# An eight-expert layer on Trainium2: the routing weight moved behind the down product, and b1 added in another place

## The chip, the cores and the metric

The kernel runs on the 8 cores of one Trainium2 chip, all with the same program and each with its own 1024 tokens. Cores 0 to 3 are on one die, 4 to 7 on the other; they don't communicate. The metric is the device time of the slowest core, in microseconds.

A core has TensorE (PE, matrix products into PSUM), VectorE (DVE), ScalarE (ACT), GpSimd (POOL, which works on SBUF only) and SyncE (SP), here the queue that issues most DMAs. Each works through its own list in order and waits on semaphores. A wait at the head of a list holds everything behind it.

## The reference, cut to what matters

```
x = x + gnn(layernorm(x))                     # attention in chunks with a mask; residual and layer norm inside
h0 = layernorm(x)                             # [1024, 128]
logits = h0 @ Wg + bg + bias                  # 8 experts
combine = top-2 of logits, softmax over the two, 0 elsewhere     # [1024, 8]
h  = relu(einsum('td,edh->teh', h0, W1) + b1) # each token through all 8 experts, 256 hidden
y  = einsum('teh,ehd->ted', h, W2) + b2
x  = x + einsum('ted,te->td', y, combine)
```

The routing weight `combine` multiplies y, and so it may be put on the hidden values before the down product, or on the product after it. `combine` is never negative. b2 and the residual x are added once per token half as a "base": x transposed, plus b2 times the routing weights.

## The kernel before, in words

Tokens are in two halves of 512 (`NQ = 2`, `QC = 512`), features on the partitions. After the attention stage (to about 103 us in the profile) comes the expert stage: 16 steps n, of which 0 to 7 are the eight experts on the first token half, 8 to 15 the same experts on the second. Values are float32, split into an upper part that TensorE's float32r takes as it is and a lower part (the rest), so that a product is three matmuls: upper by upper, upper by lower, lower by upper.

A step n goes through these functions:

- `up` (PE, L598): 6 matmuls, two 128-row chunks k of the hidden layer, into `sc[n % 2]`, a PSUM pair. It waits for the relus of step n - 2.
- `relu` (ACT, L782): relu of both chunks with b1 as the bias, PSUM to `act_r` in SBUF.
- `weighted` (DVE, L1070): `act_r` times the routing weight spread over 128 partitions, to `act_m`. For experts 0 and 1 the weight is made by TensorE in PSUM (`spread_weight`, L611, with the constant `pick`); for the other six it comes by DMA: `comb_rows` to DRAM (L283), and then back, one row broadcast to 128 partitions each (`spread`, L288).
- `upper_hidden` (ACT, L790): the upper part, `act_m` to `hid_hi`.
- `lower_hidden`: the lower part, `act_m - hid_hi`, by POOL (L425) for chunk 0 and for chunk 1 in some steps, by VectorE (L1078) for chunk 1 in step 3 and from 6 on.
- `down` (PE, L631, L634): 6 matmuls that add onto `pden`. All eight experts of a token half add into this one bank, on top of the base (L622, L625).
- `copy_y` (ACT, L796) copies `pden` to SBUF in halves, and SP writes it out.

TensorE's written order has up(n + 1) ahead of down(n - 2).

The second token half is made ready inside the first eight steps, by pieces put by hand between them: `out_project(1)` (PE, L516), `residual(1)` (DVE, L897), `stats2` (L904, L908), `centre` (L915), `norm2` (L926), `stats3`, `norm3` (L935), `turn_x2` (PE, L523, the transpose), `copy_x2` (ACT, L725, L726), `gates` (PE, L530), `choose` (twelve small steps of VectorE for the top-2, L960 to L989, with one exp by ACT after the fifth), `turn_comb` (PE, L536) and `copy_comb` (ACT, L734, L737). ScalarE also gives the two rstd values (`rstd_of`, L669, L671). In VectorE's list `stats2(1)` stands in step 0, `centre`, `norm2` and `stats3` in step 1, `norm3` in step 2, `choose` in steps 4 and 5.

## Time and profile before

| what | value |
|---|---|
| median of 3 runs | 172.99 us (171.57 to 177.8) |
| the profiled execution | 172.17 us |
| its span, slowest core (core 4) | 170.3 us, mean granted clock 0.909 |
| spans of the eight cores | 164.6 to 170.3 us |
| PE busy, share of the span | 138.4 us (81%) |
| DVE | 124.7 us (73%) |
| ACT | 105.0 us (62%) |
| POOL | 81.5 us (48%) |
| PE busy in 103.5 to 137 us (33.5 long), granted clock | 28.12 us, 0.85 |
| PE busy in 137 to 171 us (34.0 long), granted clock | 30.10 us, 0.99 |

Times in the profile are from the first instruction of the core. "Busy" is a sum of instruction lengths, and for PE these overlap, so a full PE isn't a PE at its peak. The granted clock is TensorE's: 1.00 is 2.4 GHz, 0.50 is 1.2 GHz. In a timeline, "x4" means that four instructions are merged, and the bracket names how long the engine had been idle before and what released it.

### The profile page before, as it was taken

The numbers are of one execution on the slowest core, as the hardware profiler recorded it, in microseconds if no ns is written. First come the engines' busy times: TensorE is split into PE (matmuls) and PEld (weight loads), VectorE is DVE, ScalarE is ACT, GpSimd is POOL, SyncE is SP. The second block draws the span as 40 slices with busy tenths as digits, with TensorE's granted clock in tenths as the row PEclk, the third lists the DMA queues.
The fourth block names the chain that finished last, engine by engine and source line by source line (L and its number), as shares of the span: only waits on it lengthen the run. The fifth ranks groups of instructions, "written<-read, shape, count | busy, mean of one in ns | idle before, by whom it ended". The sixth has DMA issues, their size and how long they took to land. (4 is left out here: it accounts for less than half of the span.)

```text
span 170.3 us, 2089 instructions; the slowest of 8 cores (164.6 to 170.3 us)
## 1 busy us (share of the span) xinstructions
PE 138.4 (81%) x646; PEld 75.2 (44%) x646; DVE 124.7 (73%) x212; ACT 105.0 (62%) x171; POOL 81.5 (48%) x83
## 2 busy tenths in 40 slices
PE   6439968499977999757956879799199999999992
PEld 6425625122222222312211226578078776778760
DVE  0257796399998885965455639599977985899991
ACT  3123635678859788337727695583664878768751
POOL 7101999000599435150199423266539535244670
PEclk9965999969999999996597899999855999999999
DMA  4699973969600000000000000039200008500001
GB/s 114 131 297 340 331 257 123 243 188 212 220 5 2 4 0 0 0 2 0 0 0 4 0 0 0 5 35 259 80 2 0 0 4 235 195 5 0 0 0 62
DMA packets 6554, 14.28 MB, mean 84 GB/s; under 512 B 752, under 2 KB 1408, under 8 KB 6416
## 3 DMA queue, kind: packets, MB, share of 16 engines
q1 hardware_dynamic: 6256, 13.68, 27.4%
q10 hardware_dynamic: 288, 0.48, 1.5%
q8 instruction: 5, 0.08, 0.3%
q14 instruction: 5, 0.04, 0.1%
HBM read 12.55 MB, written 1.61 MB: 83 GB/s over the span
## 5 line engine op out<-in xcount | busy, mean ns | idle before, releaser
L696 ACT ACTIVATE probs<-clipped 128x1024 f32<-128x1024 f32 x32 | 33.7, 1054 | 26.4 <-DVE clipped L877 26.3
L425 POOL TENSOR_TENSOR hid_lo<-weighted,hid_hi 128x512 fp32r<-128x512 f32 x21 | 29.4, 1413 | 25.3 <-ACT hid_hi L790 25.3
L877 DVE SCALAR_TENSOR_TENSOR clipped<-scores,adj 128x1024 f32<-128x1024 f32 x32 | 38.1, 1214 | 0.3 <-PE scores L480 0.3
L335 POOL TENSOR_TENSOR ctxs<-ctxs,part_ctx 128x512 f32<-128x512 f32 x14 | 17.9, 1278 | 29.4 <-DVE part_ctx L892 29.4
L480 PE MATMUL scores<-stack_q,stack_k 128*128 128x512 f32 x64 | 25.4, 481 | 7.6 <-DVE clipped L877 7.1
L480 PEld LDWEIGHTS scores<-stack_q,stack_k 128*128 128x128 f32 x64 | 10.4, 203 | 35.8 <-DVE clipped L877 20.6
L492 PE MATMUL pden<-probs,ones 128*32 128x512 f32 x128 | 18.8, 659 | 8.1 <-ACT lnden L703 5.2
L782 ACT ACTIVATE relu<-scores,consts 128x512 f32<-128x512 f32 x32 | 20.2, 684 | 7.2 <-PE scores L598 7.1
L504 PE MATMUL pctx<-probs,v 128*32 128x512 f32 x128 | 18.8, 662 | 0.0
L790 ACT ACTIVATE hid_hi<-weighted 128x512 fp32r<-128x512 f32 x32 | 18.4, 632 | 0.1
L892 DVE TENSOR_TENSOR part_ctx<-pctx,rden 128x512 f32<-128x512 f32 x14 | 9.6, 686 | 9.8 <-issue 7.4
L1070 DVE TENSOR_TENSOR weighted<-relu,spread 128x512 f32<-128x512 f32 x24 | 16.3, 727 | 0.2 <-ACT relu L782 0.2
L1078 DVE TENSOR_TENSOR hid_lo<-weighted,hid_hi 128x512 fp32r<-128x512 f32 x11 | 14.0, 1283 | 2.1 <-ACT hid_hi L790 2.0
L598 PE MATMUL scores<-x_hi,w_hi 128*128 128x512 f32 x32 | 13.5, 423 | 0.0
L598 PE MATMUL scores<-x_lo,w_hi 128*128 128x512 f32 x32 | 13.1, 410 | 0.0
L598 PE MATMUL scores<-x_hi,w_lo 128*128 128x512 f32 x32 | 13.1, 410 | 0.0
L631 PE MATMUL pden<-hid_hi,w_hi 128*128 128x512 f32 x32 | 11.5, 442 | 0.0
L634 PE MATMUL pden<-hid_lo,w_hi 128*128 128x512 f32 x32 | 11.1, 420 | 0.1
L340 POOL TENSOR_SCALAR w_hi<-w_raw 128x512 fp32r<-128x512 f32 x8 | 5.8, 730 | 10.2 <-DMA w_raw<-in_w 10.2
L342 POOL TENSOR_TENSOR w_lo<-w_raw,w_hi 128x512 fp32r<-128x512 f32 x8 | 10.3, 1284 | 0.7
L631 PE MATMUL pden<-hid_hi,w_lo 128*128 128x512 f32 x32 | 10.6, 413 | 0.0
L709 ACT ACTIVATE rden<-lnden 128x512 f32<-128x512 f32 x16 | 9.9, 618 | 0.0
(147 smaller groups left out, 199.8 us busy)
## 6 DMA issues: line engine op xcount, KB each, us to landing
adj<-in_adj SPq DMA_DIRECT2D x8, 512.0 KB, 13.8
spread<-comb_rows_dram SPq DMA_DIRECT2D x12, 256.0 KB, 4.9
w_raw<-in_w SPq DMA_DIRECT2D x1, 1024.0 KB, 13.7
stack_k<-qk_parts SPq DMA_DIRECT2D x4, 256.0 KB, 4.1
stack_q<-qk_parts SPq DMA_DIRECT2D x4, 256.0 KB, 5.5
w_raw<-in_w SPq DMA_DIRECT2D x4, 256.0 KB, 7.3
xall<-in_x SPq DMA_DIRECT2D x2, 256.0 KB, 6.1
out_dram<-lnden SPq DMA_DIRECT2D x4, 128.0 KB, 1.8
```

Of the source, the lines that this page charges most:

```text
L335: pool.tensor_tensor(ctxs[qc][:, :], ctxs[qc][:, :], part_ctx[g % 2][:, :], ALU.add).then_inc(s_add, 1)
L425: pool.tensor_tensor(hid[n % HIDS][1][:, k, :], act_m[n % HIDS][:, k, :], hid[n % HIDS][0][:, k, :].bitcast(F32), ALU.subtract).then_inc(( ...
L480: q = pe.matmul(sc[pair][:, i, :], stack[1][:, h, P * k:P * (k + 1)], stack[0][:, h, QC * qc:QC * (qc + 1)], start=True, stop=True)
L492: q = pe.matmul(pden[DH * h:DH * (h + 1), :], ones[:, :], probs[g % 3][:, h, :], start=True, stop=True)
L504: q = pe.matmul(pctx[g % 2][DH * h:DH * (h + 1), :], v[:, k, DH * h:DH * (h + 1)], probs[g % 3][:, h, :], start=True, stop=True)
L598: q = pe.matmul(sc[n % 2][:, k, :], w[:, e, cols], x[:, :], start=(at == 0), stop=(at == 2))
L631: pe.matmul(pden[:, :], w[:, e, P * k:P * (k + 1)], hi[:, k, :], start=False, stop=False)
L696: act.activation(probs[g % 3][:, heads, :], clipped[g % 2][:, heads, :], ACT.Exp, scale=CLIP / HALF)\
L782: act.activation(act_r[n % 2][:, k, :], sc[n % 2][:, k, :], ACT.Relu, bias=b1[:, e * HC + k:e * HC + k + 1]).then_inc(s_relu, 1)
L790: act.activation(hid[n % HIDS][0][:, k, :], act_m[n % HIDS][:, k, :], ACT.Copy).then_inc(s_hh, 1)
L877: dve.scalar_tensor_tensor(out=clipped[g % 2][:, heads, :], in0=sc[pair][:, :, :], scalar=-HALF, in1=bound[:, qc, k, :].unsqueeze(1).to_br ...
L1070: dve.tensor_tensor(act_m[n % HIDS][:, k, :], act_r[n % 2][:, k, :], weight, ALU.mult)\
```

## The change

The routing weight leaves the hidden values and multiplies the product of `down`. Each step's down product now goes to a bank of its own (`pctx[n % 2]`); VectorE multiplies it by the spread weight into one of four buffers (`weigh_y`), and POOL adds that onto an accumulator in SBUF (`add_y`). The accumulator starts as the base, which TensorE makes in `pden` and ScalarE copies (`copy_base`). The last step is weighed and added by VectorE in two halves. All eight weights come by DMA; `spread_weight` and `pick` are gone.

The relu now gives the upper part directly (`upper_hidden`), and VectorE makes the lower part as max(bank, 0) minus the upper part. So the bank must hold the value with b1 in it. In steps 0 to 7 TensorE adds b1 by a matmul of 16 rows (`b1_both`, `sel`); in steps 8 to 15 ScalarE runs two relus with a bias per chunk, one to the upper part and one back into the bank. The bank is free after the lower part, not after the relu.

The written orders change as well: `turn_comb(0)` is ahead of up(1), up(n + 1) is ahead of down(n) (not of down(n - 2)), and in VectorE's list the pieces for the second half stand one or two steps later, behind `weigh_y` of their step. `b1_raw` and `b2_raw` lie in memory that `x2` and `x2s` use later, so `copy_x2(0)` waits for the split of b2.

```diff
@@ SP
             sp.dma_start(b2_raw[:, :], t["b2"]).then_inc(s_b2, 16)
+            sp.dma_start(b1_raw[:, :], t["b1"]).then_inc(s_b1, 16)
...
-                for e in range(SPREAD_PE, E):
+                for e in range(E):
                     if c == 1:
-                        sp.wait_ge(s_m, HC * (e + 1))
+                        sp.wait_ge(s_yw, e + 1)
...
@@ POOL
-            def pick_rows():
...
+            def bias_parts():
+                pool.wait_ge(s_b1, 16)
+                pool.tensor_scalar(b1_hi[:, :], b1_raw[:, :], 1.0, 0.0, ALU.mult, ALU.add).then_inc(s_b1p, 1)
...
+                pool.tensor_tensor(b1_cut[:, :], b1_hi[:, :].bitcast(F32), minus_low[:, :].to_broadcast([2 * E, HID]),
+                                   ALU.mult).then_inc(s_b1p, 1)
...
+                pool.tensor_tensor(b1_both[:, :], b1_raw[:, :], b1_cut[:, :], ALU.add).then_inc(s_b1p, 1)
...
+                pool.tensor_tensor(sel[:, :], ident[0:2 * E, 0:E], ident[0:2 * E, E:2 * E], ALU.add).then_inc(s_sel, 1)
...
-            def lower_hidden(n, k):
...
+            def add_y(n):
+                c = n // E
+                pool.wait_ge(s_acc_in, c + 1)
+                pool.wait_ge(s_yw, n + 1)
+                if n > 0:
+                    pool.wait_ge(s_acc, n)
+                pool.tensor_tensor(acc[c][:, :], acc[c][:, :], yw[n % YWS][:, :], ALU.add).then_inc(s_acc, 1)
+            for n in range(last_expert):
+                if n == 5:
                     lower_x2()
+                add_y(n)
@@ PE
-                if n >= 2:
-                    pe.wait_ge(s_relu, HC * (n - 1))
...
+                    if n >= 2:
+                        pe.wait_ge(s_hl, HC * (n - 2) + k + 1)
+                    bank = sc[n % 2][:, k, :]
+                    if n < BIAS_BY_PE:
+                        pe.matmul(bank, b1_both[:, cols], sel[:, e:e + 1].to_broadcast([2 * E, QC]), start=True, stop=False)
+                    pe.matmul(bank, w_hi[:, e, cols], hi[:, :], start=(n >= BIAS_BY_PE), stop=False)
+                    pe.matmul(bank, w_lo[:, e, cols], hi[:, :], start=False, stop=False)
+                    pe.matmul(bank, w_hi[:, e, cols], lo[:, :], start=False, stop=True).then_inc(s_up, 1)
...
             def down(n):
+                if n < 2:
+                    pe.wait_ge(s_pc, G - 1 + n)
+                else:
+                    pe.wait_ge(s_yw, n - 1)
+                out = pctx[n % 2][:, :]
                 pe.wait_ge(s_hh, HC * (n + 1))
...
             up(0)
+            turn_comb(0)
             up(1)
-            turn_comb(0)
             out_project(1)
...
-            up(2)
-            for n in range(NQ * E + 2):
+            for n in range(NQ * E):
                 if n == 1:
-                    up(3)
-                if 3 <= n < last_expert:
+                    base(0)
+                if n + 1 < NQ * E and n >= 1:
                     up(n + 1)
+                if n == 5:
+                    gates(1)
+                if n == 7:
+                    turn_comb(1)
+                down(n)
                 if n == 4:
                     turn_x2(1)
+                if n == 8:
+                    base(1)
@@ ACT
+                if c == 0:
+                    act.wait_ge(s_wp, 18)
...
+            def upper_hidden(n, k):
+                act.wait_ge(s_up, HC * n + k + 1)
+                if n >= HIDS and k == 0:
+                    act.wait_ge(s_dn, n - HIDS + 1)
+                bank, upper = sc[n % 2][:, k, :], hid[n % HIDS][0][:, k, :]
+                if n < BIAS_BY_PE:
+                    act.activation(upper, bank, ACT.Relu).then_inc(s_hh, 1)
+                else:
+                    e = n % E
+                    bias = b1[:, e * HC + k:e * HC + k + 1]
+                    act.activation(upper, bank, ACT.Relu, bias=bias).then_inc(s_hh, 1)
+                    act.activation(bank, bank, ACT.Relu, bias=bias).then_inc(s_relu, 1)
...
+            upper_hidden(0, 0)
+            upper_hidden(0, 1)
+            copy_comb(0)
+            for n in range(1, NQ * E):
+                if n == 2:
+                    copy_base(0)
+                if n == 9:
+                    copy_base(1)
                 for k in range(HC):
+                    upper_hidden(n, k)
+                if n == 2:
                     rstd_of(mv2[:, :, :], rstd2[:, :], s_mv2, 2, s_eps2, s_r2)
+                if n == 3:
                     rstd_of(mv3[:, :, :], rstd3[:, :], s_mv3, 2, s_eps3, s_r3)
                 if n == 5:
+                    copy_x2(1)
+                if n == 6:
                     exp_difference(1)
+                if n == 7:
+                    copy_comb(1)
@@ DVE
+            def lower_hidden(n, k):
+                dve.wait_ge(s_hh, HC * n + k + 1)
+                if n >= BIAS_BY_PE:
+                    dve.wait_ge(s_relu, HC * (n - BIAS_BY_PE) + k + 1)
+                upper, lower = hid[n % HIDS]
+                dve.scalar_tensor_tensor(out=lower[:, k, :], in0=sc[n % 2][:, k, :], scalar=0.0,
+                                         in1=upper[:, k, :].bitcast(F32), op0=ALU.max, op1=ALU.subtract)\
+                    .then_inc(s_hl, 1)
+            def weigh_y(n, cols, last):
                 c, e = divmod(n, E)
+                dve.wait_ge(s_sp[e], 16 * (c + 1))
+                dve.wait_ge(s_dn, n + 1)
...
+                q = dve.tensor_tensor(yw[n % YWS][:, cols], pctx[n % 2][:, cols], spread[:, e, cols], ALU.mult)
...
             for n in range(NQ * E + 1):
                 if n <= last_expert:
                     for k in range(HC):
-                        weighted(n, k)
-                if n - 1 in LOWER_BY_DVE:
-                    lower_hidden(n - 1)
+                        lower_hidden(n, k)
+                if 1 <= n <= last_expert:
+                    weigh_y(n - 1, slice(0, QC), True)
                 if n == 0:
+                    residual(1)
+                if n == 1:
                     stats2(1)
-                if n == 1:
+                if n == 2:
                     centre(1)
                     norm2(1)
+                if n == 3:
                     stats3(1)
-                if n == 2:
+                if n == 4:
                     norm3(1)
-                if n == 4:
+                if n == 6:
                     for step in range(BEFORE_EXP):
                         choose(1, step)
-                if n == 5:
+                if n == 7:
                     for step in range(BEFORE_EXP, TOP_STEPS):
                         choose(1, step)
+            for half in range(2):
+                cols = slice(QC // 2 * half, QC // 2 * (half + 1))
+                weigh_y(last_expert, cols, half == 1)
+                dve.wait_ge(s_acc, last_expert + half)
+                dve.wait_ge((s_yh, s_yw)[half], (1, NQ * E)[half])
+                dve.tensor_tensor(acc[1][:, cols], acc[1][:, cols], yw[last_expert % YWS][:, cols], ALU.add)\
+                    .then_inc(s_acc, 1)
```

## Rows read from the trace of the kernel before

**Rows 1.** the chain of waits: start us, us, what

```profile
156.53 1.40 PE scores L598 x6
159.33 1.42 PE scores L598 x6
```

**Rows 2.** timeline, top-2 steps: start us, us, engine, line, operation

```profile
102.73 0.18 DVE L960 TENSOR_TENSOR logit<-misc,gate_bias 128x32 f32<-128x32 f32 x1
104.83 0.18 DVE L970 TENSOR_TENSOR chosen<-logit,top 128x32 f32<-128x32 f32 x1
107.61 0.19 DVE L989 TENSOR_TENSOR comb<-comb 128x32 f32<-128x32 f32 x1
136.59 0.62 PE L536 MATMUL misc<-ident,comb 128*40 128x128 f32 x4 [0.29 <-DVE comb L989]
```

**Rows 3.** timeline, a pair of ScalarE in the second half of the tokens

```profile
152.37 1.27 ACT L782 ACTIVATE relu<-scores,consts 128x512 f32<-128x512 f32 x2 [1.60 <-PE scores L598]
```

**Rows 4.** timeline, 103 to 113 us

```profile
103.52 0.50 PE L598 MATMUL scores<-x_hi,w_hi 128*128 128x512 f32 x1
107.86 0.62 PE L536 MATMUL misc<-ident,comb 128*40 128x128 f32 x4 [1.28 <-DVE comb L989]
108.32 1.06 PE L516 MATMUL pden<-consts,ctxs 128*128 128x128 f32 x8
109.13 0.59 ACT L737 ACTIVATE comb_rows<-misc 8x512 f32<-8x512 f32 x1
109.41 0.69 DVE L897 TENSOR_TENSOR res<-pden,xn 128x512 f32<-128x512 f32 x1 [1.60 <-PE pden L516]
110.02 1.28 DVE L1070 TENSOR_TENSOR weighted<-relu,pctx 128x512 f32<-128x512 f32 x2
112.86 0.60 PE L622 MATMUL pden<-ident,xall 128*128 128x128 f32 x4
```

**Rows 5.** groups by line, 103 to 171 us: count, busy, mean, idle

```profile
L335 POOL TENSOR_TENSOR ctxs<-ctxs,part_ctx 128x512 f32<-128x512 f32 x2 | 2.5, 1272 | 4.6 <-DVE part_ctx L892 4.6
L1078 DVE TENSOR_TENSOR hid_lo<-weighted,hid_hi 128x512 fp32r<-128x512 f32 x11 | 14.0, 1283 | 2.1 <-ACT hid_hi L790 2.0
```

**Rows 6.** timeline of the DMA queue of SP

```profile
112.26 3.79 SPq L288 DMA_DIRECT2D spread<-comb_rows_dram  x6
```

**Rows 7.** line 288, its first issue, at 112.26 us

```profile
DMA to landing us min/median/max: 4.1/4.1/4.1
```

**Rows 8.** timeline, VectorE's layer-norm steps of the second token half

```profile
115.10 3.10 DVE L926 SCALAR_TENSOR_TENSOR xall<-res,rstd,xall 128x128 f32<-128x128 f32 x4
118.24 0.88 DVE L904 BATCH_NORM_STATS2 st<-xall 128x6 f32<-128x128 f32 x4
119.15 0.38 DVE L908 BATCH_NORM_AGGREGATE mv<-st 128x2 f32<-128x6 f32 x4
```

**Rows 9.** line 935 on core 0: count, ns min/median/max, starts

```profile
L935 DVE TENSOR_SCALAR x<-xall,mv,rstd x4: 335/822/1317, 119.6 to 122.3; 128x128 f32<-128x128 f32 x4
```

**Rows 10.** timeline, the end

```profile
167.20 0.66 ACT L796 ACTIVATE lnden<-pden 128x256 f32<-128x256 f32 x2 [3.09 <-PE pden L634]
```

**Rows 11.** timeline of VectorE, two bounds in the attention stage

```profile
40.01 0.68 DVE L865 TENSOR_SCALAR adj<-adj 128x1024 f32<-128x1024 int32 x1
47.20 2.44 DVE L865 TENSOR_SCALAR adj<-adj 128x1024 f32<-128x1024 int32 x1
```

**Rows 12.** timeline of core 4, transpose of x2, then of core 7, routing transpose

```profile
123.73 1.12 PE L523 MATMUL misc<-ident,x 128*128 128x128 f32 x4 [3.82 <-DVE x L935]
...
131.25 0.62 PE L536 MATMUL misc<-ident,comb 128*40 128x128 f32 x4 [2.45 <-DVE comb L989]
```

**Rows 13.** windows of core 7, then 4: length, PE busy, clock, DMA

```profile
132.00:134.00 2.00, 2.00 (x8) 0.67 0.01 2
134.00:136.00 2.00, 2.00 (x6) 0.50 0.06 19
...
130.00:132.00 2.00, 2.00 (x6) 0.50 0.00 0
```

More of the change, by code:

```diff
@@ L67, in chunk_of @@
     return g // TB, g % TB
-def done_by(n, by_dve):
-    return sum((m in LOWER_BY_DVE) == by_dve for m in range(n + 1))
 def build(nc, t):
@@ L122, in build @@
         x2s = sb("x2s", [P, QC])
+        b1_raw, b1_cut = (x2[0:2 * E, HC * i:HC * (i + 1), :].rearrange("p n d -> p (n d)") for i in range(2))
+        b1_hi = x2s[0:2 * E, 0:HID].bitcast(F32R)
+        b2_raw = x2s[0:2 * E, HID:HID + D]
         logit = sb("logit", [P, TC, E])
@@ L137, in build @@
         combT = [sb(f"combT{c}", [2 * E, QC], F32R) for c in range(NQ)]
-        pick = sb("pick", [2 * E, E, P], F32R)
-        ysb = lnden
+        yw = [sb(f"y_weighted{i}", [P, QC]) for i in range(YWS - 2)]
+        acc = lnden
         with ExitStack() as attention:
@@ new lines, in base @@
+                for i in range(TC):
+                    pe.matmul(pden[:, P * i:P * (i + 1)], xall[:, TC * c + i, :], ident[:, :], start=(i == 0), stop=False,
+                              is_transpose=True)
+                for last, part in enumerate(b2):
+                    q = pe.matmul(pden[:, :], part[:, :], combT[c][:, :], start=False, stop=(last == 1))
+                q.then_inc(s_base, 1)
+            def down(n):
+                e = n % E
[3 more added lines that the diff above has]
+                    pe.wait_ge(s_yw, n - 1)
@@ L626, in down @@
                 hi, lo = hid[n % HIDS]
                 w_hi, w_lo = w_parts[1]
+                out = pctx[n % 2][:, :]
                 pe.wait_ge(s_hh, HC * (n + 1))
-                for w in (w_hi, w_lo):
+                for at, w in enumerate((w_hi, w_lo)):
                     for k in range(HC):
-                        pe.matmul(pden[:, :], w[:, e, P * k:P * (k + 1)], hi[:, k, :], start=False, stop=False)
+                        pe.matmul(out, w[:, e, P * k:P * (k + 1)], hi[:, k, :], start=(at == 0 and k == 0), stop=False)
@@ L632, in down @@
                 for k in range(HC):
-                    wait_lower(pe, n, k)
-                    q = pe.matmul(pden[:, :], w_hi[:, e, P * k:P * (k + 1)], lo[:, k, :], start=False,
-                                  stop=(e == E - 1 and k == HC - 1))
+                    pe.wait_ge(s_hl, HC * n + k + 1)
+                    q = pe.matmul(out, w_hi[:, e, P * k:P * (k + 1)], lo[:, k, :], start=False, stop=(k == HC - 1))
                 q.then_inc(s_dn, 1)
             up(0)
+            turn_comb(0)
```

183 lines of the change are left out of this document (49 added, 134 removed).

## The prediction

> **What bounds the kernel now.** I read the chain of waits, then the timeline of the slowest core (core 4, span 170.3 us), then the groups by line. All times below are on that core's clock. From about 137 us on the chain is TensorE alone: six up matmuls begin at 156.53 and the next six at 159.33, an expert every 2.80 us, so 12 matmuls at 0.233 [rows 1]. Between 103.5 and 137 the chain runs mostly through VectorE: residual, statistics, normalisation and top-2 of the second half of the tokens. These are links of one chain, whose last is the transposed routing matrix of that half, at 136.59 [rows 2]. So two things count: when that transpose T comes, and how much is left behind it. Before, up(0..7) and down(0..4) are done at T, and 19 expert halves of 1.40 us are left.
>
> The sum is made against the profiled execution (172.17 us, span 170.3); the median of the three runs is 0.82 us above it.
>
> **Prices.** An expert's up is 8 matmuls (1.87 us) in the first half, where b1 is a matmul of its own, and 6 (1.40) in the second; down stays 6. The 16 added matmuls cost 3.7 us of TensorE; the four removed spreads are a matmul each and give back 0.9 and their starts. That the moving operand is one column repeated is not in this trace: between no extra and one more 0.233 each (3.7 in all) I take none, as all matmuls here with 512 columns keep one pace. A ScalarE pass over 128x512 comes every 0.58 us with a bias (two in 1.27) [rows 3]; without one it is 0.59 long [rows 4]. The second half thus needs 4 x 0.58 = 2.3 us of ScalarE per expert, and even at 0.69 each (the bias relu's own length, as a bound for the one written back to PSUM) 2.76, below TensorE's 2.80: no cost. VectorE's new steps (lower half, weighing) each read one PSUM and one SBUF tensor: 0.69 alone, 0.60 in a row (1.28 for two) [rows 4], and three are 1.9 per expert, which fits. POOL's add is 1.27 [rows 5].
>
> **The gain that goes nowhere.** VectorE's own hid_lo steps, two SBUF inputs, took 1.28 us on average [rows 5], near twice the 0.69 of the row above, as POOL worked beside them. They vanish, but they stood in the second half, where TensorE sets 2.80 before and after. Nothing for them.
>
> **First half, step by step.** Up(0) starts at 103.52 as before. The first top-2 is unchanged, the transpose at 107.86 [rows 4]. Up(1) now stands behind it: 108.3 to 110.2, and out_project(1) (1.06) ends at 111.25, not 109.38: **1.9 us late**. VectorE's residual ends at 111.95, lower halves of expert 1 at 113.2. Then weigh_y(0) stands ahead of the statistics in VectorE's queue, and its weight comes through DRAM: rows copied at 109.72, spread issued at 112.26, landed 4.1 later [rows 4, 6, 7], 116.4. **VectorE waits 3.2 us there**; before, experts 0 and 1 had their weights by TensorE. Statistics (0.88 + 0.38) [rows 8] end at 118.3; before they followed the residual and two products only. Behind them in VectorE's queue:
> - lower(2), weigh(1): 120.1. Centre and norm2 are eight small passes, 0.34 each alone, some 0.27 in a row [rows 9], 2.2 us; before, norm2 alone took 3.10 [rows 8] with POOL beside it. I take one wait of 1.2 for POOL's add: 123.4.
> - lower(3), weigh(2), statistics: 126.5. ScalarE's rstd3 stands ahead of upper(4), so that starts at 127.1, though up(4) is done at 122.4. Lower(4) and weigh(3): 129.6. Norm3, 1.1 plus one POOL wait of 1.2: 131.9 (before, the transpose behind it began at 123.73).
> - TensorE idles from 129.5; the transpose of x2 ends 132.6, up(6) 134.5, gates 135.5, down(5) 137.1. Only then weigh(5), 137.75, and only then choose. Its steps 0 to 4 took 2.28 us in the first half of the tokens, 102.73 to 105.01 [rows 2]: 140.1.
> - exp, then upper(7) behind it on ScalarE, lower(7), weigh(6): 142.75. The other seven stood between 105.01 and 107.80 [rows 2], 2.79 less some 0.45 of an attention step among them, 2.3; they end at **T = 145.05, against 136.59: 8.5 us late**.
>
> **Behind T.** Up(0..8) and down(0..6) are done; 16 expert halves are left, not 19, which gives 4.2 us back. The base(1) work of 1.2 (from 112.86) [rows 4] is in both. From T: copies of the weights to T+1.8, four relus 2.4, lower 0.7, last matmul of down(8), base(1) 1.2: T+6.4. Now ScalarE has copy_base(1) ahead of the relus of expert 9: 0.6, relus 2.4, lower 0.7, down(9) ends T+10.45; both stretches are ScalarE's latency, not TensorE's pace, about 1.9 lost together. Up(11), down(10) T+13.25, then four experts of 2.80 and one down: T+25.9. The spreads of the second half (issued about T+3.3) are in time. The end: weigh(14) stands behind lower(15), T+26.25; POOL's add 1.27; then add, weigh, add of 256 columns, 1.3 with their waits (halves of 0.69 plus a start cost): T+28.8. From the last copy (end 167.86 [rows 10]) to the span's end took 2.44: **T+31.3 = 176.3**. That is +6.0 on 170.3.
>
> **Queues moved past.** SP issues one more load (b1, 16 KB) while it is idle, and eight spreads, not six; POOL's pick becomes five small steps. In the attention stage a bound made by VectorE took 2.44, 0.68 the rule, with pick and its followers beside it [rows 11]: what of that 1.8 comes back or goes elsewhere is open, -1.8 to +1.8, and I take 0, as POOL's next pieces fall on the same place.
>
> **The clock.** In the sum TensorE runs at its full 2.4 GHz level. It idles twice: 129.5 to 131.9 and 141.6 to 145.05, 3.4 us. Core 7 idled 2.45 us before its routing transpose, and its granted clock was then 0.67 and 0.50 in two windows of 2 us, 0.50 being the 1.2 GHz level [rows 12, 13]: 2 x 0.33 + 2 x 0.50 = 1.7 us of full-speed work lost. Core 4 still had 0.50 at 130 to 132, after a gap of 3.82 that ended at 123.73 [rows 12, 13]. I take one fall behind T: **+7.7 us in all, 172.99 + 7.7 = 180.7 us**. The Trainium skill, "TensorE: Matmul & The Clock Gate", section "Loop structure matters more than you think", says that a long wait between matmuls sends TensorE cold; by this rule a second gap falls too, which is rival A, and without it the sum would be 179.0. By those rows the trace agrees.
>
> **Rivals.**
> - *A, two falls, the first one long as on core 4.* The work from the x2 transpose to down(5) stands on the chain to T: 0.5 + 1.9 + 0.7 + 1.4 at most doubles to +3.9, so 180.7 + 3.9 = 184.6. For it: this same place was cold before; against: TensorE idles 2.4 there, not 3.82.
> - *B, no port waits.* POOL's adds are one per expert where hid_lo were two. If none meets VectorE's two-input passes, centre/norm2, norm3 and the first top-2 difference lose 1.2 each and the routing product 0.3: -3.9, and no fall: 172.99 + 6.0 - 3.9 = 175.1, **no change**. Against it: the longest of norm3's small passes took 1.32 us, the shortest 0.34 [rows 9], a wait of nearly a POOL instruction. The Trainium skill, "SBUF — State Buffer", section "SBUF: two separate sides", has VectorE and GpSimd share a port pair under an exclusive lock, which a VectorE instruction with two SBUF inputs or in a two-port mode needs; the row agrees, and by this rule B holds only where POOL happens to rest.
> - *C, faster.* The chain of the second half is hidden and TensorE sets the pace from up(1) on: 111.25 + 16 downs and 8 short ups (33.6) + 6 long ups (11.2) + two bases and the small matmuls (4.7) = 160.75, and 5.3 behind it: 166.05, 4.2 below: 168.8 us. It decides if T comes before 135.6; at 139 nothing changes. Against it: the 1.9 and 3.2 us at its root, and four places where VectorE stands behind a down that comes late.
>
> **How the numbers follow.** Forecast as summed, its own range 177 to 184: 0.50. A 0.12. B 0.26, C 0.12. What a measurement here can tell from no change is 2%, so 169.5 to 176.5. Faster is C: 0.11 after its edge; same is B with edges of the others: 0.27; slower 0.62. The range holds the forecast, A and B with the open 1.8 below it: 172.5 to 185; it leaves out C.
>
> **What would show it.** Weigh_y(0) starting near 116.4 with VectorE idle ahead of it; statistics ending near 118; norm3 near 132; T near 145; ScalarE's copy of base(1) waiting for TensorE and then 2.80 per expert to the end; a POOL add between the last lower and the final adds; clock 0.5 somewhere in 130 to 150. Wrong if T lies below 141, if ScalarE's relus in PSUM set more than 2.80, or if up(0..7) take clearly more than 1.87 each at full clock.

## The result

The changed kernel takes 180.86 us (median; 178.96 to 181.94 in four runs). The kernel before, run beside it, took 173.07 (171.57 to 177.8). The ratio is 1.044, with a 95% interval of 1.031 to 1.058: slower, by about 7.7 us. The profiled execution took 181.06 us; its slowest core is core 7, span 179.3, and the spans of the cores go from 173.5 to 179.3. Executions in which the cores of one die show a lower clock, such as the one of 177.8, count in the medians and ranges but not in the ratios.

Three marks order the comparison on every core: t0, the start of the first routing transpose; T, the start of the second; and the end of the span. Means over the eight cores of each profiled execution:

| kernel | t0 | T minus t0 | end minus T | span |
|---|---|---|---|---|
| before | 104.8 | 28.5 (28.40 to 28.74) | 34.3 | 167.6 |
| after | 105.2 | 38.5 (37.74 to 39.31) | 32.3 | 176.0 |
| forecast, core 4 | 107.86 | 37.2, before 28.7 | 33.0, before 33.7 | 178.0, before 170.3 |

So the attention stage in front of t0 hardly moved (0.4 us). The stretch from t0 to T grew by 10.0 us where 8.5 was forecast, and what is behind T shrank by 2.0 where 0.7 was (2.4 from the work, less 1.7 for a fall of the clock). Two errors of opposite sign nearly cancel in the total. The spread has a pattern: in the kernel before, end minus T is 35.2 to 35.3 on cores 2, 6 and 7, whose clock fell behind T, and 33.7 to 33.8 on the five others.

**Profile after: the chain of waits** of core 7, from the routing transpose on. Columns: start us, us, what. The rows answer to [rows 1, 2].

```profile
107.20 0.62 PE misc L534 x4
107.81 0.41 PE scores L599
108.22 0.43 PE scores L600
108.65 0.24 PE scores L601
108.89 0.23 PE scores L602
109.12 0.72 PE scores L599
...
111.42 1.71 PE pden L514 x8
113.12 1.71 PE pctx L630 x4
...
132.53 0.27 DVE x L926
132.84 0.66 PE misc L521 x4
...
139.82 1.32 DVE x L959
...
146.51 0.99 PE misc L534 x4
```

What to see: before, most of this stretch ran through VectorE. Now it is TensorE that works without a pause from t0 to 132.5, and the x2 transpose at 132.84 waited for VectorE's norm3 by 0.27 us only. Inside an up-projection, the matmul of b1 (L599) takes 0.41 and the one behind it (L600) 0.43, the two last 0.23. An expert's up is therefore 2.6 us, not 8 x 0.233 = 1.87. Only behind 138.4 does the chain leave TensorE for the top-2 steps.

**The clock of the windows** of core 7 (length, PE busy, PEld, DVE, ACT, POOL, granted clock, DMA share, GB/s). The clock is the column behind POOL.

```profile
106.00:108.00 2.00, 0.80 (x5) 0.50 (x5) 1.93 (x5) 0.34 (x2) 0.65 (x1) 1.00 0.00 0
108.00:110.00 2.00, 2.00 (x6) 1.00 (x6) 0.34 (x1) 1.62 (x3) 0.00 (x0) 0.76 0.04 8
110.00:112.00 2.00, 2.00 (x7) 1.71 (x8) 0.00 (x0) 0.55 (x1) 0.00 (x0) 0.50 0.13 6
...
114.00:116.00 2.00, 2.00 (x7) 1.51 (x7) 1.05 (x2) 0.00 (x0) 0.00 (x0) 0.53 0.99 192
...
146.00:150.00 4.00, 3.49 (x11) 2.75 (x12) 0.39 (x3) 2.41 (x5) 0.00 (x0) 0.58 0.02 4
```

The clock falls to its 1.2 GHz level within 2.5 us behind t0, and on all eight cores: for 3.4 us on cores 0, 1, 5 and 6, and for 6.8 on cores 2, 3, 4 and 7. T minus t0 is 37.7 to 37.9 on the first four and 39.2 to 39.3 on the others. Ahead of t0 TensorE idles 1.64 us. Before, with up(1) in front of the transpose, it idled 1.28 there [rows 4], and no core's clock fell at that place; all eight fell at the x2 transpose instead, within or right behind 3.8 us of idle time, for 3.4 to 10.2 us.

**Timeline of TensorE** on core 7 (start us, us, engine, line, operation, in brackets the idle time ahead and its releaser):

```profile
105.17 0.40 PE L602 MATMUL scores<-x_lo,w_hi 128*128 128x512 f32 x1
107.20 0.62 PE L534 MATMUL misc<-ident,comb 128*40 128x128 f32 x4 [1.64 <-DVE comb L980]
107.74 0.48 PE L599 MATMUL scores<-sel,b_both 16*128 16x512 f32 x1
```

The fall costs up(1) 1.0 us on this core (3.6 instead of 2.6) and out_project(1) 0.65 (1.71 instead of 1.06); on core 4, where the clock was 0.50 from 106 to 112, the cost was larger. A shorter fall (3.4 us, 0.58 in the last row) came around T on cores 2, 3 and 7, whose end minus T is 32.5 to 32.8; the five others kept 1.00 there and have 31.8 to 32.1.

### The profile page after: what moved, and what is told of

It reads as the page before. It is cut to its first block and busy times, and to the rows that moved or that the text cites. A ratio compares the mean times of both kernels' runs of the same rounds, so it can differ in the third digit from the quotient of the medians.

```text
span 179.3 us, 2107 instructions; the slowest of 8 cores (173.5 to 179.3 us)
## 1 busy us (share of the span) xinstructions
PE 143.0 (80%) x658; PEld 76.2 (43%) x658; DVE 117.1 (65%) x220; ACT 96.2 (54%) x153; POOL 72.1 (40%) x82
## 3 DMA queue, kind: packets, MB, share of 16 engines
q1 hardware_dynamic: 6720, 14.74, 28.5%
## 5 line engine op out<-in xcount | busy, mean ns | idle before, releaser
L690 ACT ACTIVATE probs<-clipped 128x1024 f32<-128x1024 f32 x32 | 33.7, 1054 | 25.6 <-DVE clipped L868 25.4
L426 POOL TENSOR_TENSOR lnden<-lnden,y_weighted 128x512 f32<-128x512 f32 x15 | 19.5, 1301 | 47.6 <-DVE y_weighted L1061 34.1
L1050 DVE SCALAR_TENSOR_TENSOR hid_lo<-scores,hid_hi 128x512 fp32r<-128x512 f32 x32 | 21.5, 687 | 16.2 <-ACT scores L783 11.4
L490 PE MATMUL pden<-probs,ones 128*32 128x512 f32 x128 | 17.6, 616 | 10.2 <-ACT lnden L697 7.3
L600 PE MATMUL scores<-x_hi,w_hi 128*128 128x512 f32 x32 | 14.7, 460 | 0.0
L778 ACT ACTIVATE hid_hi<-scores 128x512 fp32r<-128x512 f32 x16 | 9.3, 594 | 8.2 <-PE scores L602 8.1
L601 PE MATMUL scores<-x_hi,w_lo 128*128 128x512 f32 x32 | 12.8, 400 | 0.0
L1061 DVE TENSOR_TENSOR y_weighted<-pctx,spread 128x512 f32<-128x512 f32 (+1 forms) x17 | 11.1, 651 | 2.3 <-DMA spread<-comb_rows_dram 1.1
L630 PE MATMUL pctx<-hid_hi,w_hi 128*128 128x512 f32 x32 | 11.3, 438 | 0.9 <-ACT hid_hi L782 0.9
L782 ACT ACTIVATE hid_hi<-scores,consts 128x512 fp32r<-128x512 f32 x16 | 11.3, 703 | 1.2 <-PE scores L602 1.1
L633 PE MATMUL pctx<-hid_lo,w_hi 128*128 128x512 f32 x32 | 11.0, 426 | 0.0
L332 POOL TENSOR_TENSOR w_lo<-w_raw,w_hi 128x512 fp32r<-128x512 f32 x8 | 10.6, 1327 | 0.7
L783 ACT ACTIVATE scores<-scores,consts 128x512 f32<-128x512 f32 x16 | 10.8, 678 | 0.0
L630 PE MATMUL pctx<-hid_hi,w_lo 128*128 128x512 f32 x32 | 10.8, 421 | 0.0
L490 PEld LDWEIGHTS pden<-probs,ones 128*32 128x32 f32 x128 | 2.9, 107 | 17.6 <-ACT probs L690 11.0
```

Of the source, the lines that this page charges most:

```text
L426: pool.tensor_tensor(acc[c][:, :], acc[c][:, :], yw[n % YWS][:, :], ALU.add).then_inc(s_acc, 1)
L490: q = pe.matmul(pden[DH * h:DH * (h + 1), :], ones[:, :], probs[g % 3][:, h, :], start=True, stop=True)
L600: pe.matmul(bank, w_hi[:, e, cols], hi[:, :], start=(n >= BIAS_BY_PE), stop=False)
L601: pe.matmul(bank, w_lo[:, e, cols], hi[:, :], start=False, stop=False)
L630: pe.matmul(out, w[:, e, P * k:P * (k + 1)], hi[:, k, :], start=(at == 0 and k == 0), stop=False)
L633: q = pe.matmul(out, w_hi[:, e, P * k:P * (k + 1)], lo[:, k, :], start=False, stop=(k == HC - 1))
```

## The experiments

The kernel before took 172.28, 171.41 and 172.53 us (medians) on the three chips that were used. Ratios are against it. T minus t0 and end minus T are ranges over the cores of each profiled execution.

### Is it b1's matmul, and what about it

**wide_bias.** b1 is left out of the first half: in the place of its matmul stands one over 128 rows, so that eight matmuls of one shape are left.

```diff
-  pe.matmul(bank, b1_both[:, cols], sel[:, e:e + 1].to_broadcast([2 * E, QC]), start=True, stop=False)
+  pe.matmul(bank, w_hi[:, e, cols], hi[:, :], start=True, stop=False)
```

> Left out: b1 in the first eight steps; the bias matmul becomes one more ordinary matmul, 128 rows stationary and the x tile moving, so the count of eight per up stays. In the changed kernel an up with bias took 2.60 us (b1 matmul 0.41, the one behind it 0.43, the other two 0.23), not the 1.87 of eight equal ones. Theory Q (16 rows or the repeated column slow two of four matmuls, the count does not): up takes 1.87 here. Rival N (any fourth matmul costs this): 2.6. For the whole time: theory L (the list order of VectorE and ScalarE sets T, TensorE's extra 0.73 per up only fills waits) 178 to 181 us; rival P (TensorE's slow ups set the first half) 8 x 0.73 = 5.8 less, near 175.

179.46 us, ratio 1.044 [1.037, 1.052]. The up takes 1.86 us; T minus t0 is 34.7 to 37.8 instead of 37.7 to 39.3 (means 36.2 and 38.5). From the chain of core 4:

```profile
126.88 0.23 PE scores L599
127.11 0.23 PE scores L600
```

So the pace of the forecast exists, for matmuls over 128 rows. But the ratio is that of the kernel after, whose own interval is 1.031 to 1.058. Of the 5.2 us that seven shorter ups take off TensorE's work between t0 and T, at most 2.3 reach T on the mean (a lighter fall of the clock at t0 is in them), and end minus T is 0.5 longer. With short ups the chain goes back to where the forecast had it: on core 4 it runs through the routing weight's transfer (3.41 us), weigh_y(0) at 110.35, VectorE and ScalarE. Weigh_y(0) starts 6.8 us behind t0 on core 4, which has the shortest T minus t0 (34.7), and 8.7 and 9.9 us on cores 1 and 3, which have the longest (37.7 and 37.8). The two limits lie side by side.

The run also says something on the clock. Ahead of t0 TensorE idles 2.2 us here, and 2.7 in act_bias below, both longer than the 1.64 of the kernel after; yet the clock falls around t0 on three cores here and on one there. In the runs that keep both the gap and the 16-row matmuls on its two sides (dense16, pe_bias, ln_early, base_early) it falls on all eight. So the length of the gap alone doesn't decide. That the 16-row matmuls do is what this comparison over runs suggests; it was not tested by itself.

**dense16.** Still 16 rows, but the moving operand is 512 different columns instead of one repeated (b1's values are replaced).

```diff
-  pe.matmul(bank, b1_both[:, cols], sel[:, e:e + 1].to_broadcast([2 * E, QC]), start=True, stop=False)
+  pe.matmul(bank, b1_both[:, cols], hi[0:2 * E, :], start=True, stop=False)
```

> Left out: b1 in the first eight steps; the bias matmul keeps its 16-row stationary part but its moving operand is a full tile of x (16 rows, 512 different columns), not one column repeated. If the repeated column is what is slow, the bias matmul comes back to 0.23 and the up to 1.87 to 2.2; if the 16 rows are (a change of rows between neighbouring matmuls), L599 stays 0.41 and L600 0.43, and the up 2.60.

180.23 us in its one run, T minus t0 37.8 to 39.4. Chain of core 4:

```profile
119.51 0.43 PE scores L599
119.94 0.43 PE scores L600
120.37 0.23 PE scores L601
```

The repeated column costs nothing; the 16 rows do. What is late in the trace is the load of the weights. **Timeline of TensorE's weight loads** in the kernel after, core 4, one up-projection:

```profile
114.76 0.18 PEld L599 LDWEIGHTS scores<-sel,b_both 16*128 16x128 f32 x1
115.29 0.19 PEld L600 LDWEIGHTS scores<-x_hi,w_hi 128*128 128x128 f32 x1 [0.35 <-issue]
115.40 0.19 PEld L601 LDWEIGHTS scores<-x_hi,w_lo 128*128 128x128 f32 x1
```

The load for the first 128-row matmul (L600) starts at 115.29, when the 16-row matmul of 115.14 to 115.36 is nearly over; the next load (L601) starts 0.11 later, beside the running matmul. On the same core the chain has "115.14 0.22 PE scores L599" for this up, since base(0)'s matmuls just ahead also have 16 rows: the price is for the change of rows, once each way, 0.2 us. The kernel before had such a change too, behind its base. Timeline of the weight loads before, core 4, where nothing is loaded for 0.37 us ahead of the first 128-row load and no other engine is waited for:

```profile
114.04 0.30 PEld L631 LDWEIGHTS pden<-hid_hi,w_hi 128*128 128x128 f32 x2 [0.37 <-issue]
```

The Trainium skill, "TensorE: Matmul & The Clock Gate", section "Step-by-step: what each phase is for", says that TensorE pulls a weight load ahead of running matmuls when the row groups don't conflict or when it goes to the background buffer. The loads among the 128-row matmuls agree (one each 0.23 us, no gap); at the change of rows the load is not pulled ahead.

**act_bias** and **pe_bias** put the same way of adding b1 into both halves.

```diff
-BIAS_BY_PE = E
+BIAS_BY_PE = 0        # act_bias
+BIAS_BY_PE = 2 * E    # pe_bias
```

> b1 by two relus of ScalarE in all sixteen steps, no bias matmul. TensorE has 8 x 1.2 = 9.6 us less work; ScalarE has 16 more relus of 0.58, 9.3 us more, 2.3 per step where up and down are 2.8. Theory L: T moves by at most 2 us either way, since every step of VectorE waits for 1.2 us longer relus but meets downs that come earlier: 178 to 181 us. Rival P (TensorE's pace in the first half): 173 to 175 us.

182.28 us, ratio 1.059 [1.053, 1.066]; T minus t0 36.8 to 41.1. Slower than either theory gave. ScalarE's second relu has VectorE wait for it. Timeline of VectorE, core 7, behind rstd3 (ScalarE's relus of expert 4 begin at 126.02, with rstd3 ahead of them):

```profile
127.35 0.69 DVE L1050 SCALAR_TENSOR_TENSOR hid_lo<-scores,hid_hi 128x512 fp32r<-128x512 f32 x1 [1.80 <-ACT scores L783]
128.50 0.69 DVE L1050 SCALAR_TENSOR_TENSOR hid_lo<-scores,hid_hi 128x512 fp32r<-128x512 f32 x1 [0.46 <-ACT scores L783]
```

In the kernel after, this wait is 1.09 and both halves follow at once. So on this core ScalarE's two relus hold up VectorE's chain in the first half. On this core the clock is also low behind the x2 transpose (six matmuls of 0.43 each from 132.95 on). Between t0 and T the clock is at the lower level for 4.2 to 11.5 us on the eight cores, against 3.4 to 7.0 in the kernel after, so a part of the loss is clock. How much each of the two gives was not taken apart.

> b1 by TensorE in all sixteen steps. In the second half TensorE is the bound: an expert took 2.72 there. With the price of 2.60 for an up it is 3.9 to 4.0 per expert, some 7 to 9 us more over seven steps, less the 1 to 2 us that ScalarE's double relus cost right behind T: 186 to 189 us. If the slow pair comes only in the cold first half, the expert takes 3.2 and the time is 183 us.

185.48 us, ratio 1.078 [1.072, 1.084], just under the 186 that was expected at least. T minus t0 is as in the kernel after (37.7 to 39.3); end minus T is 36.5 on seven cores and 38.1 on one, instead of 31.8 to 32.8. An expert behind T costs 2.60 of up and 1.38 of down, 3.98 in the chain (from 156.61 to 160.59 on core 4), where the kernel after needs 2.72. Here the 16-row matmul counts in full, since TensorE alone sets the pace. It also shows that the split of the change is right for the second half: there ScalarE's four relus (pitch 0.57) stay below TensorE's pace.

### Is it the order around t0, and the clock

**up1_first.** Up(1) goes ahead of the first routing transpose again, as before.

```diff
 up(0)
+up(1)
 turn_comb(0)
-up(1)
 out_project(1)
```

> Of the written order only up(1) goes back ahead of turn_comb(0), as in the kernel before; all else is the changed kernel. There TensorE stood idle some 2 us ahead of turn_comb(0), its clock was at 0.50 right behind it, and up(1) and out_project(1) took 4.6 and 1.7 us. Theory: with up(1) in the gap, the clock stays at 1.00 through out_project, the residual starts 5 us earlier after t0 (the first routing transpose), and then the statistics wait for the weight's DMA, so that only some 1 to 2 us reach T: T - t0 near 36 to 37 (from 38.5), 179 us. Rival (the chain of the second half starts at the residual and nothing else holds it): the full 5 us, 176 us. Rival (no effect, TensorE's pace): 180 to 181 us.

183.76 us, ratio 1.063 [1.055, 1.072], above every time that was expected; the kernel after has 1.044 [1.031, 1.058]. The clock no longer falls at t0 on any core. T minus t0 is 35.3 to 35.9 on four cores, a little under the 36 to 37 that were expected, and 36.7 on core 3, but 39.5 to 41.9 on cores 1, 6 and 7. Windows of core 7:

```profile
126.00:128.00 2.00, 0.30 (x3) 0.06 (x1) 2.00 (x5) 0.00 (x0) 1.26 (x1) 1.00 0.00 0
128.00:130.00 2.00, 2.00 (x7) 1.37 (x8) 1.68 (x3) 1.09 (x2) 0.18 (x1) 0.70 0.00 0
130.00:134.00 4.00, 4.00 (x13) 2.66 (x11) 1.04 (x2) 1.19 (x2) 2.33 (x2) 0.50 0.00 0
...
138.00:142.00 4.00, 4.00 (x8) 2.50 (x9) 2.77 (x7) 0.83 (x3) 1.56 (x1) 0.50 0.00 2
142.00:146.00 4.00, 4.00 (x11) 3.07 (x10) 2.16 (x4) 0.48 (x1) 0.67 (x1) 0.52 0.00 0
```

With a full clock at t0, TensorE is early enough to run out of work at the x2 transpose, on all eight cores (idle 1.70 to 1.73 us, waiting for VectorE's norm3). On cores 1, 6 and 7 the clock then falls, for 13.7, 6.8 and 17.1 us, at a place where eleven and more microseconds of TensorE's work stand on the chain. The five cores that kept 1.00 nearly up to T won 1.8 to 3.2 us, where 1 to 2 were expected. On these five T comes 28.6 us behind the start of weigh_y(0), to 0.03 us: there the routing weight's transfer is on the chain.

**fill.** The order of the change stays; eight extra matmuls whose result is thrown away fill the gap at t0.

```diff
 up(0)
+pe.wait_ge(s_ln, G)
+for _ in range(8):
+    pe.matmul(pden[:, :], w_parts[0][0][:, 0, 0:P], x2p[0][0][:, :], start=True, stop=True)
 turn_comb(0)
```

> The kernel after, with eight extra 512-column matmuls into the bank of the softmax sums (their result is thrown away) put on TensorE in the gap ahead of the first routing transposes, where it idled 1.65 us; they must cost no more than the gap's rest, since each is 0.23 to 0.4 us: eight of them at 0.23 are 1.9 us, so t0 itself may come up to 0.5 us later. Theory (it is the idle gap that lets the granted clock fall to 0.50 in the six microseconds behind t0): the clock stays at 1.00 there on most cores, up(1) takes 2.6 us in place of 4.6 and out_project(1) 1.06 in place of 1.7; the residual comes 2.6 us earlier, the wait for the routing weights' transfer, 0 to 1.1 us in the kernel after, grows to 2 to 3 and takes most of that back: T minus t0 36.5 to 38.5 (37.8 to 39.2 after), time 178.5 to 180.9 us. Rival (the clock falls there whatever TensorE does, since all eight cores show it): clock 0.50 behind t0 as before, time 181.0 to 182.

183.59 us, ratio 1.060 [1.053, 1.068]. The clock behaved as the theory had it and the time did not. The clock is 1.00 behind t0 on all eight cores, and on five T minus t0 is 36.1 to 36.2, against 37.7 to 39.3 in the kernel after. So the fall at t0 costs 1.6 us where it lasts 3.4, and 3.1 where it lasts 6.8. But on cores 0, 3 and 4 it is 44.0, 39.2 and 40.4. There the routing weight landed late: weigh_y(0) starts 8.2, 10.6 and 8.4 us behind t0, on the five others 6.5 to 7.3. Timeline of VectorE on core 3 (t0 105.28), then on core 1 (t0 105.21):

```profile
115.89 0.69 DVE L1064 TENSOR_TENSOR y_weighted<-pctx,spread 128x512 f32<-128x512 f32 x1 [4.57 <-DMA spread<-comb_rows_dram]
...
112.51 0.69 DVE L1064 TENSOR_TENSOR y_weighted<-pctx,spread 128x512 f32<-128x512 f32 x1 [1.26 <-DMA spread<-comb_rows_dram]
```

On core 3 no fall comes before T, so its 3 us are the transfer's alone, and here too T comes 28.6 us behind weigh_y(0). On cores 0 and 4 a fall comes on top. Windows of core 0:

```profile
128.00:132.00 4.00, 2.30 (x10) 1.42 (x9) 4.00 (x8) 0.81 (x3) 1.26 (x1) 0.94 0.00 0
132.00:136.00 4.00, 4.00 (x12) 2.53 (x11) 0.97 (x2) 1.40 (x3) 2.51 (x2) 0.50 0.00 0
...
140.00:146.00 6.00, 6.00 (x13) 3.75 (x13) 3.95 (x8) 1.31 (x3) 1.56 (x1) 0.50 0.00 1
```

On cores 0 and 4 it is the late fall of up1_first, by another edit: norm3 is late by way of the transfer, TensorE pauses 1.70 and 1.60 us at the x2 transpose, and the clock is low for 17.1 and 6.8 us. Core 3 paused 1.71 us there and kept its clock; on the five others VectorE released the transpose after 0.16 or 0.17 us, and no fall followed at that place. The time of the kernel is that of its slowest core, so late cores among the eight cost more than the fast ones give.

### Is it the place of VectorE's steps

**ln_early.** The pieces of layer norm and top-2 of the second half stand one or two expert steps earlier in the queues of VectorE, ScalarE and TensorE (on POOL one). In VectorE's loop:

```diff
-n == 1: stats2(1)               +n == 0: residual(1), stats2(1)
-n == 2: centre(1), norm2(1)     +n == 1: centre(1), norm2(1), stats3(1)
-n == 3: stats3(1)
-n == 4: norm3(1)                +n == 2: norm3(1)
-n == 6, 7: choose(1, ...)       +n == 4, 5: choose(1, ...)
```

> The changed kernel with the pieces of the second token half put back to earlier steps on all engines: statistics in step 0 (ahead of the first weighing), centre, norm2 and statistics in step 1, norm3 in step 2, choose in steps 4 and 5 of VectorE; the transposes, gates, copies and rstd one or two steps earlier on TensorE and ScalarE. Theory (placement behind weigh_y sets T): T comes 4 to 6 us earlier, but fewer expert halves are done by then (one step, 4.0 us of TensorE's work with the long ups), so the time falls by 1 to 4 us: 177 to 180 us. Rival (TensorE's pace with long ups is the bound once the chain is out of the way): T - t0 falls and end - T grows by as much, 180 to 181 us.

177.12 us, ratio 1.028 [1.018, 1.038]. T minus t0 is 31.7 to 33.2: 6 us less than after, of which some 1.4 are given back behind T (end minus T 33.7), because fewer experts are done at T. On core 4 the chain from t0 to T is TensorE alone, with ups of 2.6 us at full clock: with the pieces early, the price of the 16 rows is on the chain. Against the kernel before that is not clear of 2%; of the single edits to the kernel after it gives most, and it is one that the change itself pulled: it issued these pieces one or two steps later than the kernel before did.

**ln_early_up1** is ln_early with the edit of up1_first.

> Both of the two: pieces early, and up(1) ahead of turn_comb(0). Theory (one chain from out_project to T): the two add, and since the statistics no longer stand behind the weight's DMA, the early residual counts in full: T - t0 at 30 to 33, the time 173 to 176 us. Rival (TensorE's long ups bound): no better than the better of the two alone, about 178 us.

179.49 us, ratio 1.037 [1.027, 1.048]: a miss. Seven cores have T minus t0 of 29.3 to 33.4, core 2 has 38.7. The clock sorts them. On core 4 it never falls between t0 and T (29.3), on core 6 it is low for 3.4 us (30.9), on five cores for 6.8 (32.6 to 33.4), and on core 2 for 20.5, from 119.6 on (38.7). On the seven that fall, TensorE had paused for 1.2 to 2.3 us, at most 3 us earlier; on core 4 it paused for 1.1.

**base_early.** base(1) is issued one expert earlier.

```diff
-if n == 8:
+if n == 7:
     base(1)
```

> The kernel after, with the base of the second half (TensorE's four matmuls) issued in the step of expert 7 in place of expert 8, so that ScalarE's copy of it does not stand between the transposes T and the first relus of expert 9. Theory of the prediction (this copy and its wait cost the path behind T up to 1.9 us): the end comes 30.5 to 31.5 us after T, in place of 31.8 to 32.8, with T minus t0 longer by at most the base's own 0.7 us; time 179.5 to 180.9. Rival (what ends the run is TensorE and the last expert, and the copy is hidden): end minus T stays 31.8 to 32.8, time 180.5 to 181.5.

179.71 us in its one run. End minus T is 29.6 to 31.3 (after: 31.8 to 32.8), T minus t0 is unchanged. Timeline of ScalarE, core 7 of the kernel after, where T is 146.51:

```profile
150.49 0.67 ACT L783 ACTIVATE scores<-scores,consts 128x512 f32<-128x512 f32 x1
153.98 0.60 ACT L787 ACTIVATE lnden<-pden 128x512 f32<-128x512 f32 x1 [2.82 <-PE pden L615]
154.48 0.68 ACT L782 ACTIVATE hid_hi<-scores,consts 128x512 fp32r<-128x512 f32 x1
```

and core 6 of base_early, where T is 146.75:

```profile
150.77 0.67 ACT L783 ACTIVATE scores<-scores,consts 128x512 f32<-128x512 f32 x1
151.46 0.60 ACT L787 ACTIVATE lnden<-pden 128x512 f32<-128x512 f32 x1
152.35 0.69 ACT L782 ACTIVATE hid_hi<-scores,consts 128x512 fp32r<-128x512 f32 x1 [0.29 <-PE scores L602]
```

The relus of expert 9 start 2.4 us sooner from T, and about 1.8 us of it reach the end on the mean of the cores (32.3 to 30.5). That is close to the forecast's "1.9 lost together" behind T; the forecast laid it to two stretches, and this run does not take them apart.

### All of it together

**best2** is ln_early_up1 with base(1) one step earlier and b1's matmul over 128 rows, of which 112 are zero:

```diff
-b1_both = sb("b1_both", [2 * E, HID], F32R)
+b1_both = sb("b1_both", [P, HID], F32R)        # rows 16 to 127 are zero, as in sel
-pe.matmul(bank, b1_both[:, cols], sel[:, e:e + 1].to_broadcast([2 * E, QC]), start=True, stop=False)
+pe.matmul(bank, b1_both[:, cols], sel[:, e:e + 1].to_broadcast([P, QC]), start=True, stop=False)
```

> As the run with both orders, and b1's matmul over 128 rows, with zeros below the 16 that hold b1 and the selector (so the result is the same and no matmul changes its number of rows), and base(1) one step earlier, so that ScalarE's copy of it does not hold the relus. By the run in which a 128-row matmul stood in b1's place an up is then 1.82, not 2.60: 8 x 0.78 = 6.2 us less of TensorE's work. Theory (after the chain is early, TensorE is the bound): 5 to 6 us below the run with both orders, 168 to 171 us. Rival (VectorE's list is the bound still): 1 to 2 us below it, 173 us.

171.31 us, ratio 0.998 [0.994, 1.002]: level with the kernel before, and a little above the 168 to 171 that were expected. T minus t0 is 26.6 to 29.3. Now the weight's way through DRAM is on the chain, as the forecast had feared for the kernel after. Chain of core 5:

```profile
109.80 1.56 DMA comb_rows_dram<-comb_rows
111.37 4.16 DMA spread<-comb_rows_dram
...
115.55 0.07 DVE y_weighted L1064
...
116.16 2.20 DVE res L909 x4
```

VectorE's centre stood behind weigh_y(0), which waited for that transfer, though centre needs nothing from it.

**best3** is best2 with the layer norm's pieces ahead of weigh_y in their steps:

```diff
 lower_hidden(n, 0), lower_hidden(n, 1)
-weigh_y(n - 1)
-n == 0: residual, stats2    n == 1: centre, norm2, stats3    n == 2: norm3
+n == 0: residual, stats2, centre    n == 1: norm2, stats3    n == 2: norm3
+weigh_y(n - 1)
```

> best2 (layer norm pieces and expert 1's up-projection early, b1's matmul over 128 rows of which 112 are zero), with the layer norm's pieces now ahead of the first weigh_y in their steps, so that they do not stand behind the routing weights' transfer, which best2's chain waits for until 115.5 us (1.56 + 4.16 us). Theory (in best2 the chain from t0 to T runs through that transfer and VectorE): T minus t0 falls from 26.6 to 29.3 us to 25.5 to 27.5, time 169 to 170.7 us, 1 to 2% under the kernel before. Rival (TensorE is the bound of this stretch by now: nine up and eight down products in it are about 24 us at full clock, and what is won is lost to waits for PSUM or to the clock): T minus t0 as in best2, time 171 to 172.5.

164.33 us, ratio 0.953 [0.949, 0.957], in six runs: faster than the kernel before by 4.3 to 5.1%, and more than was expected. T minus t0 is 23.1 to 23.2 on all eight cores, end minus T 32.2 to 32.5. Windows of core 7:

```profile
106.00:108.00 2.00, 2.00 (x16) 1.82 (x14) 1.56 (x4) 1.65 (x3) 0.00 (x0) 1.00 0.02 4
...
116.00:120.00 4.00, 4.00 (x22) 3.32 (x21) 3.21 (x8) 1.46 (x4) 1.95 (x2) 1.00 1.03 222
120.00:124.00 4.00, 4.00 (x23) 3.46 (x22) 3.26 (x7) 1.80 (x4) 3.16 (x3) 1.00 0.27 102
124.00:128.00 4.00, 4.00 (x19) 3.27 (x19) 3.88 (x9) 1.43 (x3) 1.28 (x1) 1.00 0.00 0
```

TensorE is busy in every microsecond of them and its clock stays at the full level; best2's core 5 had 2.03 of 4.00 busy from 116 to 120 and a clock of 0.69 from 124 to 128. T minus t0 fell by 5.1 us on the mean from best2 to best3, where 1 to 2 were expected. The two cores of best2 without a fall between t0 and T (26.6 and 27.3) show 3.4 to 4.1 for the wait for the transfer; on the six others, low for 3.4 or 6.8 us, the clock lost behind it comes on top. VectorE on core 5 of best3:

```profile
110.44 1.14 DVE L909 SCALAR_TENSOR_TENSOR res<-res,mv,rows 128x128 f32<-128x128 f32 x4
...
115.06 0.66 DVE L1064 TENSOR_TENSOR y_weighted<-pctx,spread 128x512 f32<-128x512 f32 x1
```

Centre starts at 110.44 and not at 116.16, and the first weighing finds its weight there. With TensorE as the bound, ln_early and best3 differ by 8.5 to 10.1 us in T minus t0. Six ups by 0.75 are 4.5 of it, and up(1), which best3 has ahead of t0, is 2.6 at full clock; the rest, 1.4 to 3.0, would be clock. It fits: in ln_early the clock is low for 3.4 or 6.8 us, which by fill cost 1.6 and 3.1. That is arithmetic: best3 with a 16-row b1 wasn't run.

## Why the prediction was right or wrong

The times below are those of core 7, counted from its t0 of 107.20; the forecast's are counted from 107.86.

| step | forecast | measured |
|---|---|---|
| up(1) ends | +2.3 | +4.2 |
| out_project(1) ends | +3.4 | +5.9 |
| residual ends | +4.1 | +6.7 |
| weigh_y(0) starts | +8.5 | +8.9 |
| statistics end | +10.4 | +10.8 |
| norm2 ends | +15.5 | +17.6 |
| norm3 ends | +24.0 | +25.6 |
| down(5) ends | +29.2 | +31.2 |
| weigh(6) ends | +34.9 | +36.7 |
| T | +37.2 | +39.3 |

- **The order of the links held.** The sequence that was written down (late up(1), weight transfer, statistics, centre, norm3, x2 transpose, down(5), top-2) is the sequence of the trace. ln_early shows that the time lies there: moving the pieces alone gives 6 us of T minus t0, of the 10 by which it grew.
- **The price of b1's matmul was wrong.** The step "between no extra and one more 0.233 each (3.7 in all) I take none, as all matmuls here with 512 columns keep one pace" is the term that was mis-sized. It measured 0.37 extra at each b1 matmul, 0.73 per expert (2.60 against 1.87): 5.8 us for 16 matmuls, above the upper bound too, because the row from which the bound came had no change in the number of rows. The kernel before's own trace had the change of rows, at its base. In this change the price is hidden for more than half: wide_bias shortened T minus t0 by 2.3 us on the mean, of 5.2, and its ratio is the same 1.044. Where TensorE is the bound, as behind T in pe_bias or up to T in ln_early, it counts in full. The prediction's own sign of being wrong, ups that "take clearly more than 1.87 each at full clock", came true here.
- **"TensorE idles from 129.5" did not happen.** With ups of 2.6 TensorE is never ahead; it waited 0.27 us for norm3. The other idle time it named, ahead of T, came and measured 2.8 us, not 3.45. The loss enters between statistics and norm2, where lower(2) waits for an up that comes late.
- **The clock was placed wrongly.** The forecast had one fall behind T, for 1.7 us. The profile shows it at t0; filling the gap (fill) or putting up(1) back into it (up1_first) removes it, and by fill it costs 1.6 to 3.1 us. The forecast moved up(1), counted its 1.9 us, and did not ask what the gap left behind does to the clock. A short fall around T came on three cores and cost them some 0.6 us; the kernel before had one behind T on three cores too, for 1.5, so the clock there gave time back.
- **The wait of 3.2 us for the weight was mostly hidden:** 1.10 on core 7, none on core 4. The transfer landed nearly when forecast (8.9 us behind t0 on core 7 against 8.5); the late residual filled the wait. Hence the table's two columns meet at weigh_y(0), after a difference of 2.6: the cost of the fall at t0 and of this wait lie beside each other. In fill, up1_first and best2 the wait is in the open.
- **Port waits were rightly assumed, and rival B fell.** Centre took 2.17 for its four passes (1.91 on core 6) where norm2, with POOL at rest, took 1.14, and norm3 took 2.10. The top-2 difference (L959) took 1.38 and the routing product (L966) 1.08, where the first half's took 0.42 and 0.18. That is about 1.0 each, the 3.9 us that B was worth, shared out a little differently. The Trainium skill, "SBUF — State Buffer", section "SBUF: two separate sides", has the two engines lock each other out of a shared port pair; the trace agrees: on core 7 POOL adds begin at 121.67, 130.89, 139.30 and 144.05, beside these four steps, and none runs beside norm2 at 123.66.
- **Behind T** the work gave 31.8 to 32.1 on the five cores without a fall there, where 31.3 was summed, so 1.7 of gain and not 2.4: the right parts and a slightly large gain, the copy of base(1) shown by base_early, the pace of 2.72 against 2.80, the POOL add (1.26 and 1.30) and the two halves of the last weighing where forecast. ScalarE's relu back into PSUM took 0.68 and its pitch was 0.57, so it cost nothing, as written.
- **Rival C** (TensorE sets the pace from up(1) on, 168.8 us) is a kernel of the kind that best3 is, which at 164.3 lies even below it. In the change as made, the steps' places kept it away.

Rival A's four terms (0.5 + 1.9 + 0.7 + 1.4) add up to 4.5 us, not 3.9; the forecast does not rest on them.

In total: +1.5 us in front of T and -1.3 behind it, against the sum. The path was right; that the time agrees so closely with 180.7 is luck.

## What to carry to other kernels

When a change moves a block out of a gap of TensorE, price the gap as well as the block: read the clock in the windows behind it, on every core. Closing one gap can move the fall to the next pause, as it did on three cores of up1_first and two of fill. Put nothing that waits for a transfer through DRAM ahead of work that doesn't need it in a queue that runs in order. A small matmul among full ones is priced by its own row count against its neighbours', and padding it with zeros to the rows of its neighbours can be cheaper than the small one.

## What the runs showed of the hardware

- A change between 16-row and 128-row matmuls of 512 columns costs about 0.2 us each way at full clock (0.41 and 0.43 for matmuls that take 0.23 among their like); a repeated moving column costs nothing. The same bias over 128 rows, 112 of them zero, takes 0.22 to 0.23.
- A pause of TensorE of 1.64 us at t0 was followed by the 1.2 GHz level on all eight cores of the kernel after, for 3.4 or 6.8 us; pauses of 2.2 (wide_bias) and 2.7 (act_bias) at the same place on three cores and on one. A pause of 1.60 to 1.73 at the x2 transpose was followed by it on three cores of eight in up1_first and on two of three in fill, for 6.8 to 17.1 us, with TensorE busy throughout. Why one core falls and the next does not, and why it lasts longer at one place, stays open.
- In five cores of up1_first and one of fill, without a fall before T, the time from the first weighing to T is 28.6 us, to 0.03; what differs among them is when the routing weight lands, 6.7 to 10.6 us behind t0.
- VectorE's steps with one PSUM and one SBUF input (hid_lo, the weighing) kept 0.68 to 0.69 us throughout the kernel after (mean 0.687 over 32), where hid_lo with two SBUF inputs took 1.28 before [rows 5]. The gain is real, but in the second half it lies beside TensorE's pace, as forecast.
